# Queries of seven chunks split from float32 after the bounds, not chunk by chunk

### What does this kernel compute?

```python
def attn(x):                         # on the layer norm of x
    C_q  = x @ Wq_d + bq_d           # 12 numbers a row
    C_kv = x @ Wkv_d + bkv_d         # 4 numbers a row, keys and values of all heads
    q = (C_q @ W_qk + b_qk).reshape(b, s, 32, 4)
    scores = einsum('bqhd,bkd->bhqk', q, C_kv) / 2
    attn = softmax(scores)
    V = (C_kv @ Wv_u + bv_u).reshape(b, s, 32, 32)
    return einsum('bhqk,bkhd->bqhd', attn, V).reshape(b, s, 1024) @ Wo + bo

x = x + attn(layernorm(x))
x = x + ffn(layernorm(x))            # x @ W.T + bias + low-rank updates
```

### Which lines change?

ScalarE no longer writes the bf16 rounding of the queries; `move_q` leaves the float32 copy alone, and one semaphore counts it. GpSimd rounds that copy itself, so a split has four operations in place of three. Chunk 0 is split and stored where it was; chunks 1 to 7 are split after `min_ready`, which VectorE sets when the largest bound is known, and SyncE stores them after the loads of the first weights. The first loads of queries wait for the store of chunk 0, where they waited for chunks 0, 2 and 4. VectorE waits for the last split before it uses `part_f` for the weights.

```diff
@@ -208,7 +208,7 @@
         caug_ready = sem("caug_ready")
         lat_split = sem("lat_split")
         q_read = sem("q_read")
-        q_here = [sem("q_here0"), sem("q_here1")]
+        q_here = sem("q_here")
         q_split = sem("q_split")
         part_own = sem("part_own")
         q_stored = [sem("q_stored0"), sem("q_stored1")]
@@ -351,10 +351,7 @@
             load_tiles(RING + 1)
             store_q(0, 0)
             load_tiles(RING + 2)
-            store_q(1, 1)
             load_tiles(RING + 3)
-            for c in range(2, CHUNKS - 4):
-                store_q(c, c % 2)
             def store_shifts(b, first, last):
 
                 for j in range(first, last):
@@ -368,12 +365,10 @@
                     src = qd[bass.ds(g * 4 + h, 1), :, bass.ds(c * N, N)].rearrange("a r n -> (a r) n")
                     sp.dma_start(q_in[TILE * h:TILE * h + KEYS, slot, :], src).then_inc(done, 16)
 
-            for c in (CHUNKS - 4, CHUNKS - 3):
-                store_q(c, c % 2)
             sp.wait_ge(shift_split, 1)
             store_shifts(0, 0, 1)
 
-            sp.wait_ge(q_stored[0], Q_STORES * (CHUNKS // 2))
+            sp.wait_ge(q_stored[0], 2 * Q_STORES)
             sp.wait_ge(first_shift, SHIFT_BLOCKS * 16)
             load_q(0, 0, 0, q_loaded[0])
             load_q(0, 1, 1, q_loaded[1])
@@ -393,7 +388,7 @@
             for half in range(2):
                 sp.dma_start(w_stage[half][:, :, :].rearrange("p t (a n) -> p (t a) n", n=N),
                              wo[:, half * N:(half + 1) * N].rearrange("(a p) n -> p a n", p=P)).then_inc(stage_in[half], 16)
-            for c in (CHUNKS - 2, CHUNKS - 1):
+            for c in range(1, CHUNKS):
                 store_q(c, c % 2)
             sp.wait_ge(shift_split, 2)
             store_shifts(1, 0, CB)
@@ -512,19 +507,24 @@
 
                 slot = c % 2
                 rest, parts = part_f[:, 1, :], q_parts[:, slot]
-                pool.wait_ge(q_here[slot], 2 * (c // 2) + 2)
-                pool.tensor_tensor(rest, q_f32[:, c * N:(c + 1) * N], parts[:, 0, :], ALU.subtract).then_inc(part_own, 1)
-                pool.wait_ge(part_own, 2 * c + 1)
+                q = q_f32[:, c * N:(c + 1) * N]
+                pool.wait_ge(q_here, c + 1)
+                pool.wait_ge(q_stored[slot], Q_STORES * (c // 2 + 1))
+                pool.tensor_copy(parts[:, 0, :], q).then_inc(part_own, 1)
+                pool.wait_ge(part_own, 3 * c + 1)
+                pool.tensor_tensor(rest, q, parts[:, 0, :], ALU.subtract).then_inc(part_own, 1)
+                pool.wait_ge(part_own, 3 * c + 2)
                 pool.tensor_copy(parts[:, 1, :], rest).then_inc(part_own, 1)
-                pool.wait_ge(part_own, 2 * c + 2)
+                pool.wait_ge(part_own, 3 * c + 3)
                 pool.tensor_tensor(parts[:, 2, :], rest, parts[:, 1, :], ALU.subtract).then_inc(q_split, 1)
                 pool.wait_ge(q_split, c + 1)
 
             for c in range(CHUNKS):
                 deviations_x(c)
-                if c >= 2:
-                    split_q(c - 2)
-            for c in (CHUNKS - 2, CHUNKS - 1):
+                if c == 2:
+                    split_q(0)
+            pool.wait_ge(min_ready, 1)
+            for c in range(1, CHUNKS):
                 split_q(c)
 
             pool.wait_ge(prep_ok, PREP_W)
@@ -578,13 +578,10 @@
                 act.wait_ge(q_ps, START + c + 1)
                 nc.scalar.activation(q_abs[:, c, :], ps[:, 7, :], ACT.Abs, bias=bqk_sb[:, 1:2], scale=SCALE).then_inc(q_read, 1)
 
-            def move_q(c, slot, rounds):
-                act.wait_ge(q_stored[slot], Q_STORES * (rounds + 1))
+            def move_q(c):
                 act.wait_ge(q_ps, START + c + 1)
-                nc.scalar.activation(q_parts[:, slot, 0, :], ps[:, 7, :], ACT.Identity, bias=bqk_sb[:, 1:2], scale=SCALE
-                                     ).then_inc(q_here[slot], 1)
                 nc.scalar.activation(q_f32[:, bass.ds(c * N, N)], ps[:, 7, :], ACT.Identity, bias=bqk_sb[:, 1:2], scale=SCALE
-                                     ).then_inc(q_here[slot], 1)
+                                     ).then_inc(q_here, 1)
 
             def move_r(c):
 
@@ -605,7 +602,7 @@
                         move_r(c)
                     if kb == KB - 1 and c:
                         move_values(c - 1)
-                        move_q(c - 1, (c - 1) % 2, (c - 1) // 2)
+                        move_q(c - 1)
                         move_q_abs(c - 1)
 
             move_chunk(0)
@@ -617,7 +614,7 @@
             move_values(CHUNKS - 1)
             move_q_abs(CHUNKS - 1)
             round_latents(CHUNKS - 1, 1)
-            move_q(CHUNKS - 1, 1, CHUNKS // 2 - 1)
+            move_q(CHUNKS - 1)
 
             act.wait_ge(tight_ok, 1)
             with act.If(act.value_load(tight[:, :], min_val=0, max_val=1) < 1):
@@ -1416,6 +1413,7 @@
                 m = PREP_VO + half
                 dve.wait_ge(prep_ps, m)
                 split_three_pass(w_vo[:, 0, bass.ts(half, N)], w_vo[:, 1, bass.ts(half, N)], ps[:, SHARED, :], prep_ok)
+            dve.wait_ge(q_split, CHUNKS)
             for half in range(2):
                 m = PREP_PART + half
                 dve.wait_ge(prep_ps, m)
```

### What does the profiler show before the change?

How to read it: one execution, slowest core, us unless ns; L and a number is a source line. 1 busy time by engine, 2 the same in 40 slices (tenths; PEclk the granted TensorE clock), 3 DMA queues, 4 the chain that set the end, 5 groups by cost and what they waited for, 6 DMA issues and landing times.

```text
span 2057.6 us, 36111 instructions
## 1 busy us (share of the span) xinstructions
PE 1970.9 (96%) x15134; PEld 707.3 (34%) x15134; DVE 470.5 (23%) x1134; ACT 1964.0 (95%) x2185; POOL 207.4 (10%) x212
## 2 busy tenths in 40 slices
PE   8989898999999999999999999999999999999999
PEld 5412222333333333333333333333333333333337
DVE  7713433111121211112121111211111111212115
ACT  6799999999999999999999999999999999999980
POOL 4500010000110011000110001100100001100021
PEclk9999999999999999999999999999999999999999
DMA  8442010000010001000010000000010000100011
GB/s 320 145 136 85 3 49 5 3 26 26 13 36 15 26 13 46 5 18 21 26 36 3 26 26 30 19 15 26 24 35 5 26 14 26 36 16 13 26 42 42
DMA packets 45805, 77.42 MB, mean 38 GB/s; under 512 B 15886, under 2 KB 29766, under 8 KB 45642
## 3 DMA queue, kind: packets, MB, share of 16 engines
q1 hardware_dynamic: 43296, 75.02, 10.8%
q10 hardware_dynamic: 2346, 0.09, 0.1%
HBM read 51.23 MB, written 23.86 MB: 36 GB/s over the span
## 4 chain that ended last, share of the span: by engine, by line
ACT 46%; PE 36%; issue 14%; DVE 0%; DVEq 0%
ACT probs L642 46%; PE ps L948 17%; PE ps L993 10%; PE ps L937 7%; PE ps L982 2%; PE ps L971 0%; PE ps L977 0%; DVE y L1489 0%; PE ps L1110 0%; PE ps L1106 0%; DVE o_t L1545 0%; ACT o_t L657 0%; ACT o_sb L654 0%; DVE recip L1537 0%; DVE o_q L1539 0%
## 5 line engine op out<-in xcount | busy, mean ns | idle before, releaser
L642 ACT ACTIVATE probs<-ps 128x1024 f32<-128x1024 f32 x2048 | 1895.2, 1046 | 13.2 <-PE ps L937 4.8
L948 PE MATMUL ps<-probs,c_wide 128*32 128x512 f32 x8192 | 1004.5, 599 | 0.0
L937 PE MATMUL ps<-q_in,key_t 27*128 27x512 bf16 x4096 | 403.9, 385 | 74.3 <-ACT probs L642 70.7
L993 PE MATMUL ps<-w_eff,xn_t 128*128 128x512 f32 x1344 | 394.2, 418 | 0.0
L937 PEld LDWEIGHTS ps<-q_in,key_t 27*128 27x128 bf16 x4096 | 102.8, 91 | 714.9 <-ACT probs L642 708.2
L948 PEld LDWEIGHTS ps<-probs,c_wide 128*32 128x32 f32 x8192 | 202.9, 108 | 388.8 <-issue 220.5
L1489 DVE SCALAR_TENSOR_TENSOR y<-ps,nw,y 128x512 f32<-128x512 f32 x64 | 48.1, 751 | 1014.3 <-PE ps L993 1002.8
L993 PEld LDWEIGHTS ps<-w_eff,xn_t 128*128 128x128 f32 x1344 | 228.2, 188 | 101.5 <-issue 69.8
L539 POOL TENSOR_TENSOR y<-y,ffn_bias 128x1024 f32<-128x1024 f32 x32 | 76.5, 2392 | 1336.6 <-DVEq L1510 1336.6
L534 POOL TENSOR_TENSOR y<-y,attn_bias 128x1024 f32<-128x1024 f32 x32 | 75.9, 2387 | 468.3 <-DMA y<-in_L_attn_x_dram 468.2
L1473 DVE TENSOR_TENSOR y<-ps,y 128x512 f32<-128x512 f32 x56 | 38.7, 692 | 143.5 <-PE ps L971 143.5
(11 more groups left out here) (170 smaller groups left out, 605.6 us busy)
## 6 DMA issues: line engine op xcount, KB each, us to landing
y<-in_L_attn_x_dram SPq DMA_DIRECT2D x40, 512.0 KB, 4.1
out_dram<-y SPq DMA_DIRECT2D x31, 512.0 KB, 2.6
area<-in_L_attn_x_dram SPq DMA_DIRECT2D x16, 512.0 KB, 9.1
q_in<-q_parts SPq DMA_DIRECT2D x256, 27.0 KB
q_parts<-q_parts_sb SPq DMA_DIRECT2D x48, 128.0 KB, 2.6
xn<-in_L_attn_x_dram SPq DMA_DIRECT2D x8, 512.0 KB, 8.8
y<-in_L_attn_Wo_dram SPq DMA_DIRECT2D x1, 2048.0 KB, 8.6
xn<-in_L_attn_Wo_dram SPq DMA_DIRECT2D x1, 2048.0 KB, 13.3
```

The source lines that it names most:

```text
L642: nc.scalar.activation(probs[:, (c * STEPS + step) % PROBS, bass.ts(pair, 2 * N)], ps[:, 2 * (i % SCORE_SLOTS):2 * (i % SCORE_SLOTS) + 2, ...
L937: last = nc.tensor.matmul(ps[:, at, :], key_t[TILE * h:TILE * h + KEYS, bass.ts(b * KT + kt, P)], q_in[TILE * h:TILE * h + KEYS, g % 2, :] ...
L948: last = nc.tensor.matmul(ps[32 * h:32 * h + 32, SUMS, :], c_wide[:, b * KT + kt, at:at + 32], probs[:, (c * STEPS + step) % PROBS, bass.t ...
L993: last = nc.tensor.matmul(ps[:, SHARED, :], xn_t[:, t % 2, a, kb, :], w_eff[:, b, kb, bass.ts(half, N)], start=(kb + i == 0), stop=(kb == ...
```

### What were the times without the change?

| what | value |
|---|---|
| time, median of 3 (lowest to highest) | 2059.66 us (2059.62 to 2060.17) |
| the profiled execution's own time | 2059.42 us |
| its span in the trace | 2057.6 us |
| ScalarE busy | 1964.0 us (95%) |
| TensorE matmul busy | 1970.9 us (96%) |
| VectorE busy | 470.5 us (23%) |
| GpSimd busy | 207.4 us (10%) |
| first exponential starts | 93.23 us |
| last query split of GpSimd starts | 88.58 us |
| VectorE starts to split the last chunk's latents | 92.22 us |
| VectorE's first copy of a prepared weight (waits for all stores of shifts) | 132.33 us |

### Did it help?

The edit cost 0.88% of the run time.

The change makes the kernel slower: 2078.36 us (2077.47 to 2078.92, 6 runs) against 2060.29 us for the kernel before in the same comparison, a ratio of 1.0088 with a 95% interval of 1.0078 to 1.0098. The profiled span is 2075.7 us against 2057.6 us, 18.1 us more.

What follows compares the result with a forecast made beforehand. The prediction took ScalarE's exponentials to bound the kernel once attention begins. An earlier start of -0.75 us plus a 0.3 us delay gave -0.45 us, so 2059.2 us, with 8 chances in 10 between 2057.6 and 2060.9 us.

Steps and rivals of the forecast that it cites:

- The exponentials bound the kernel: In attention, 133 ScalarE exponentials fill 122.42 us without idle time; the change can only move their start at 93.23 us or add a gap.
- Seven late splits and stores of 4 us each: GpSimd's splits and SyncE's stores of chunks 1 to 7: expected at 4 us each, with no cost from the stores counted.
- the way to slower: Seven splits and stores of 6 us each hold shift stores beyond 132.33 us, starving ScalarE some 5 us: 2064.5 us; slower, chance 0.06.
- ScalarE's dropped move gives nothing: First stage: TensorE sets the 8.62 us chunk period, so dropping ScalarE's 0.70 us bf16 move per chunk only adds slack.
- The first exponential comes 0.75 us earlier: End of first stage: with GpSimd idle, VectorE's reduction, the verdict and the first exponential start about 0.75 us earlier.
- The late splits delay the fourth exponential by 0.3 us: Start of attention: VectorE's last latent split, beside GpSimd's late splits, ends at 96.05 us; about 0.3 us lost with the semaphore.

### Why was the prediction wrong?

The prediction was 2059.2 us, no change beyond 0.2%; the kernel took 2078.36 us, 18 us more than before. The main cause: SyncE issues its transfers one after another, and the seven late query stores stand between the weight loads and the stores of the second batch's shifts. VectorE's first copy of a prepared weight waits for those shifts to be stored. It came at 151.32 us where it had come at 132.33 us, TensorE stood 17.6 us behind it, and ScalarE's exponentials, which bound the kernel, paused for 17.35 us. With the stores of the shifts put ahead of the query stores, and nothing else changed, the kernel took 2063.95 us against 2060.14 us.

- **The exponentials bound the kernel, and the change can only move their start or put a gap into them.** Right, and the gap was the outcome: the span grew by 18.1 us, of which 17.35 + 1.71 us are two gaps and -1.46 us is the earlier start.
- **Seven late splits and stores of 4 us each end in time; with 6 us each the kernel would take 2064.5 us.** This is the step that failed. It named the right wait as the way to slower, but gave slower a chance of 0.06 and the wait about a quarter of its size (4.8 us). I had counted the seven from the moment the bounds are in, near 90 us. SyncE issued the first store only at 103.59 us, because the weight loads ahead of it took its time from 88.53 us on. From there the seven chunks took 40.82 us, 5.8 us each: close to the 6 us, and not the 4 us. Their stores were all issued at 144.41 us, and those of the shifts took 5.69 us more. The pace came from the two slots that GpSimd puts the parts into: the six stores of the first late chunk had landed at 118.3 us, beside the weight loads, and then each pair of chunks took 9.23 us, since a split, the issue of its stores and their landing follow one another. The kernel before showed the place of the queue: there SyncE issued the last two chunks' stores from 108.69 us and the shifts until 127.80 us, which left little before 132.33 us. The prediction has no row of SyncE.
- **What the parts of that step cost.** With separate memory for each chunk's parts, so that GpSimd waits for no store, the kernel took 2070.05 us, and the pause 9.62 us: the round trip through two slots is about 8 us of the loss. The rest is put down to SyncE's queue, with the weight loads ahead and 42 issues of mostly 0.60 us; no run moved the stores ahead of these loads. With the shifts alone put first, 3.3 us stayed, because SyncE loads the queries of the third group of heads only after the late stores; TensorE waited for them until 152.27 us. With both edits together, no gap was left, and the kernel took 2058.36 us against 2059.63 us (ratio 0.9983 to 1.0002).
- **ScalarE's dropped move gives nothing, as TensorE sets the chunk's period.** Right. A chunk took 8.62 us on TensorE before and 60.00 - 51.39 = 8.61 us after. With GpSimd rounding but every chunk split and stored in the first stage, the kernel took 2058.61 us against 2060.14 us, no measurable difference.
- **The first exponential comes 0.75 us earlier, as GpSimd no longer slows VectorE's split of the latents.** It came 1.46 us earlier. The wait that this step priced did go: the reduction that opens the chain to the bounds started 86.19 - 85.35 = 0.84 us after its values were ready, as VectorE was still busy, and 0.03 us after them with the change. What the step left out is that the values themselves were ready 0.79 us sooner; 0.2 us of this was there before the first chunk was through, which the change does not touch. 0.55 us is a wait of TensorE for VectorE in the fourth chunk, which is gone. Ahead of it, a VectorE subtraction took 1.54 us beside the first operation of GpSimd's split before, a subtraction of 1.16 us, and 0.98 us after, where the split starts with the rounding, 0.60 us. With every chunk split and stored in the first stage, but with that rounding, it took 0.98 us too, the wait of 0.84 us fell to 0.13 us, and the first exponential came 1.05 us earlier. So most of the gain came without GpSimd idle at the end of the stage, and that the start moved the way this step said was in part luck.
- **The late splits delay the fourth exponential by 0.3 us.** Wrong. The prediction's own rows give 0.06 us, and the rest, for a semaphore, has no row. VectorE's last split of latents did run slowly beside GpSimd, but it took 3.20 us and not 3.83 us. It ended at 93.96 us, before the fourth exponential was due (91.77 + 3 x 0.92 = 94.53 us), and the first 48 exponentials show no gap.

The Trainium skill, "GPSIMD Engine Reference", section "Key points", says that GpSimd shares its SBUF interfaces with VectorE, and that VectorE's instructions in a two-port mode or with two SBUF inputs feel it. The trace agrees: a VectorE subtraction with two SBUF inputs took 1.68 us beside a GpSimd split before the change and 0.69 us without one after it, and a reduction that reads PSUM took 0.69 us with a split beside it and without.

### What carries over to other kernels?

Work that is moved off a stage lands in some engine's queue, and what stands behind it there waits too: before moving a transfer, list what its issuing engine must still issue, and by when each of those is needed. Here the moved stores themselves were needed only for the second chunk's attention, which begins 256 exponentials after the first, and they cost 18 us through twelve small stores and a load behind them. Count a late chain from where its queue reaches it, with issue, landing and the number of slots in series, not from where its data is ready.

### What did the runs show of the hardware?

Issuing a store of 128 KB took SyncE mostly 0.60 us, 0.64 us from one to the next, so 42 of them are 27 us of SyncE alone. Beside the load of `Wo` the first took 3.58 us. The Trainium skill, "DMA: Bandwidth & Descriptors", section "Issuing engines are not separate DMA queues", says that starting transfers from several engines saves only the time on the sequencer, usually small beside the transfer. In this trace it was not small: of the 2.1 us from the start of a store's issue to its landing the issue took 0.60 us, and six issues took 6 x 0.64 = 3.84 us. No run here starts the stores from several engines.

The pause cost more than its own length. The granted clock of TensorE by stretches of 5 us after the change (busy us and count of PE, PEld, DVE, ACT and POOL; PEclk; DMA share; GB/s):

```profile
135.00:140.00 5.00, 0.00 (x0) 0.00 (x0) 0.00 (x0) 0.92 (x2) 3.19 (x5) 0.91 0.59 201
140.00:145.00 5.00, 0.00 (x0) 0.00 (x0) 0.00 (x0) 0.00 (x0) 0.63 (x1) 0.50 0.42 141
...
150.00:155.00 5.00, 3.43 (x20) 1.35 (x24) 1.50 (x4) 1.74 (x2) 0.00 (x0) 0.50 0.16 40
155.00:160.00 5.00, 4.47 (x40) 1.10 (x32) 2.39 (x11) 3.29 (x5) 0.00 (x0) 0.88 0.00 0
```

While TensorE stood still its clock fell to 0.50, that is 1.2 GHz, and it was still there when work came back at 151.57 us: sixteen value products took 3.32 us in the chain, where 1.85 us was usual before, and ScalarE waited another 1.71 us for the next scores.
